# A decoder layer on one core: the q, k and v projections as three F32R products of split halves, and the load of x moved in SyncE's queue

**Profile.** The page is one execution under the profiler, slowest core; times in us unless marked ns, Lnnn a source line. Parts: engine busy times, 40 slices in busy tenths (PEclk is TensorE's granted clock), DMA queues, the critical chain, the costliest instruction groups (busy, mean ns, idle before and its releaser), DMA issues.

```text
span 3204.7 us, 76256 instructions
## 1 busy us (share of the span) xinstructions
PE 3032.4 (95%) x26624; PEld 2397.4 (75%) x26624; DVE 2537.6 (79%) x6901; ACT 1753.8 (55%) x3317; POOL 1254.0 (39%) x1785
## 2 busy tenths in 40 slices
PE   5899999999999999999999999999959999999998
PEld 3667777777777777777777777777639999999998
DVE  3778888888888878888888788878748888888877
ACT  2555566556656655655665566555515445454544
POOL 3333333333333433343333333333314454544544
PEclk8999999999999999999999999999969999999999
DMA  5755565555555654565556555654324433434343
GB/s 87 118 114 105 102 114 111 103 102 114 112 101 105 113 112 99 108 115 107 99 110 118 102 99 108 119 105 94 77 78 146 142 136 128 146 123 146 129 173 131
DMA packets 323388, 364.65 MB, mean 114 GB/s; under 512 B 61886, under 2 KB 289470, under 8 KB 323008
## 3 DMA queue, kind: packets, MB, share of 16 engines
q1 hardware_dynamic: 309616, 325.63, 47.1%
q0 software_dynamic: 12576, 33.64, 3.3%
q10 hardware_dynamic: 816, 0.53, 0.1%
HBM read 146.45 MB, written 44.11 MB: 59 GB/s over the span
## 4 chain that ended last, share of the span: by engine, by line
PE 69%; DVE 13%; issue 8%; POOL 7%; DMA 1%; SPq 1%; ACT 1%; POOLq 0%; DVEq 0%; ACTq 0%
PE psum L665 13%; PE psum L1034 11%; PE psum L1018 10%; PE psum L660 7%; PE psum L764 4%; POOL rows_dram L1680 4%; PE psum L718 3%; PE psum L715 3%; PE psum L751 3%; PE psum L742 3%; PE psum L709 3%; DVE negmax L1270 2%; PE psum L868 2%; PE psum L748 2%; PE psum L766 2%
## 5 line engine op out<-in xcount | busy, mean ns | idle before, releaser
L1087 ACT ACTIVATE PA<-psum 128x512 f32<-128x512 f32 x512 | 306.2, 598 | 379.8 <-PE psum L751 375.8
L1270 DVE TENSOR_REDUCE negmax<-psum 128x2 f32<-128x512 f32 x512 | 344.1, 683 | 106.4 <-PE psum L718 97.2
L1206 ACT ACTIVATE hT_high<-psum,b_sb 128x512 fp32r<-128x512 f32 (+1 forms) x304 | 196.8, 647 | 400.4 <-PE psum L1018 372.8
L1093 ACT ACTIVATE PC<-psum 120x512 f32<-120x512 f32 x512 | 302.9, 594 | 175.3 <-PE psum L844 174.2
L1267 DVE TENSOR_REDUCE negmax<-psum 128x4 f32<-128x512 f32 x256 | 177.0, 691 | 195.0 <-PE psum L718 189.0
L1275 DVE TENSOR_REDUCE cnegmax<-psum 128x4 f32<-128x480 f32 x512 | 318.3, 642 | 10.9 <-PE psum L830 9.2
L1034 PE MATMUL psum<-wo_high,hT_low 128*128 128x256 f32 x1072 | 307.2, 287 | 3.5 <-DVE hT_low L1582 3.5
L1034 PE MATMUL psum<-wo_low,hT_high 128*128 128x256 f32 x1072 | 303.2, 283 | 0.0
L1034 PE MATMUL psum<-wo_high,hT_high 128*128 128x256 f32 x1072 | 303.2, 283 | 0.0
L1582 DVE TENSOR_TENSOR hT_low<-hT,hT_high 128x512 fp32r<-128x512 f32 (+1 forms) x304 | 257.1, 867 | 50.1 <-ACT hT L1207 28.7
L665 PE MATMUL psum<-zT,wqk_sb 128*128 128x256 f32 x1024 | 266.3, 383 | 3.0 <-DVE q_rest L1293 2.2
(11 more groups left out here) (235 smaller groups left out, 8277.5 us busy)
## 6 DMA issues: line engine op xcount, KB each, us to landing
QP<-q_parts SPq DMA_DIRECT2D x384, 128.0 KB
KP<-k_parts SPq DMA_DIRECT2D x384, 128.0 KB, 4.6
QC<-cq_parts SPq DMA_DIRECT2D x384, 128.0 KB, 3.8
w_high<-w_high_dram SPq DMA_DIRECT2D x38, 1024.0 KB
w_low<-w_low_dram SPq DMA_DIRECT2D x38, 1024.0 KB
x_in<-in_x SPq DMA_DIRECT2D x64, 256.0 KB, 4.7
x_res<-in_x SPq DMA_DIRECT2D x64, 256.0 KB, 5.5
x<-x SPq DMA_DIRECT2D x64, 256.0 KB, 5.4
```

The source lines that it names most:

```text
L1087: act.activation(dst, psum[:, ST_BANKS[n % 2], :], ACT.Exp, scale=D ** -0.5).then_inc(exp_done.sem, 1)
L1093: act.activation(PC[0:M, 2 * n:2 * n + 2, :].rearrange("p h n -> p (h n)"), psum[0:M, ST_BANKS[n % 2], :], ACT.Exp, scale=D ** -0.5).then_ ...
L1270: dve.tensor_reduce(negmax[:, 1, h:h + 2], bank.rearrange("p (h k) -> p h k", h=2), AX_X, ALU.max).then_inc(max_done.sem, 1)
```

**Timings so far.**

- median of three executions: 3206.54 us (3200.3 to 3207.85)
- the profiled execution, its own time: 3206.65 us
- its span (first to last instruction): 3204.7 us
- PE clock granted, mean: 0.983 of full speed
- busy share of PE, PEld, DVE, ACT, POOL: 95%, 75%, 79%, 55%, 39%
- instructions: 76256

**Computes.**

```
x = x + attention(layernorm(x))          # 16 heads of 16, causal, with bias
x = x + cross_attention(layernorm(x), ctx)
x = x + ffn(layernorm(x))                # top-1 of 4 experts, 256 -> 1024 -> 256
```

```
qkv = jnp.einsum('btc,oc->bto', x, W) + b        # x: after the layernorm, W: 768 x 256
q, k, v = jnp.split(qkv, 3, axis=-1)
```

**Patch.**

1. The weights of q and k (`wqk_sb`) and of v (`wv_sb`) become a high and a low half in F32R, made once at the start: ACT rounds the high halves, the DVE subtracts. The PE waits for `wqkv_low_made`.
2. `zT` becomes `zT_high` (ACT, as before, but in F32R) and `zT_low`, which the DVE makes from PSUM and `zT_high` in slot 13 (`subtract_high_z`). `project_q` waits for it.
3. Each projection has six F32R matmuls (three per 128 inputs) in place of two of fp32 (`project_split`).
4. In SyncE's list `load_x` goes from behind the high part of k to behind its low part.

```diff
@@ SyncE, body
                 if runs(i, 0):
                     pack(i, par, K_PARTS, 0, k_parts, k_high, k_packed, KP, st_made)
-                if runs(i, -2) and begun(i):
-                    load_x(i + 2, par)
                 if runs(i, 0):
                     pack(i, par, K_PARTS, 1, k_parts, k_mid, k_packed, KP, st_made)
                     pack(i, par, K_PARTS, 2, k_parts, k_low, k_packed, KP, st_made)
+                if runs(i, -2) and begun(i):
+                    load_x(i + 2, par)
@@ PE
+            def project_split(bank, lhs, rhs, width, m):
+
+                products = [(a, z) for kc in range(KC) for a, z in ((lhs(kc, m)[1], rhs(kc)[0]), (lhs(kc, m)[0], rhs(kc)[1]), (lhs(kc, m)[0], rhs(kc)[0]))]
+                for n, (a, z) in enumerate(products):
+                    last = pe.matmul(psum[:, bank, m * width:(m + 1) * width], a, z, start=(n == 0), stop=(n == len(products) - 1))
+                return last
...
             def project_q(b, m):
                 if m == 0:
-                    pe.wait_ge(zT_copied.sem, zT_copied.value(b))
-                last = project(7, lambda kc, m: wqk_sb[:, kc, m * P:(m + 1) * P], lambda kc: zT[:, kc, :], T, m)
+                    pe.wait_ge(zT_low_made.sem, zT_low_made.value(b))
+                last = project_split(7, lambda kc, m: w_halves(kc, slice(m * P, (m + 1) * P)), z_halves, T, m)
...
-            pe.wait_ge(wqk_by_dim, 2 * KC)
+            pe.wait_ge(wqkv_low_made, 2 * KC + 1)
@@ ACT
-                        copy_z(i + 1, xT_made, v_made, zT, 7, zT_copied)
+                        copy_z(i + 1, xT_made, v_made, zT_high, 7, zT_copied)
...
+            copy(wv_high[:], wv_in).then_inc(wqk_by_dim, 1)
@@ DVE
+            def subtract_high_z(b):
+                dve.wait_ge(zT_copied.sem, zT_copied.value(b))
+                dve.tensor_tensor(zT_low[:].rearrange("p c n -> p (c n)"), psum[:, 7, :], zT_high[:].rearrange("p c n -> p (c n)"), ALU.subtract).then_inc(zT_low_made.sem, 1)
...
+                    if n == 13 and runs(i, -1):
+                        subtract_high_z(i + 1)
...
+            for kc in range(KC):
+                for w in range(2):
+                    dve.wait_ge(wqk_by_dim, 2 * kc + w + 1)
+                    dve.tensor_tensor(wqk_low[:, kc, w * C:(w + 1) * C].rearrange("p (c d h) -> p c d h", c=KC, d=D),
+                                      wqk_in[:, kc, w * C:(w + 1) * C].rearrange("p (h c d) -> p c d h", c=KC, d=D),
+                                      wqk_high[:, kc, w * C:(w + 1) * C].rearrange("p (c d h) -> p c d h", c=KC, d=D), ALU.subtract).then_inc(wqkv_low_made, 1)
+            dve.wait_ge(wqk_by_dim, 2 * KC + 1)
+            dve.tensor_tensor(wv_low[:], wv_in, wv_high[:], ALU.subtract).then_inc(wqkv_low_made, 1)
```

More of the change, by code:

```diff
@@ L133, in decoder_kernel @@
         minus_half = sb("minus_half", [P, TS])
-        wqk_sb = sb("wqk_sb", [P, KC, 2 * C])
-        wv_sb = sb("wv_sb", [P, KC, C])
+        wqk_high = sb("wqk_high", [P, KC, 2 * C], F32R)
+        wqk_low = sb("wqk_low", [P, KC, 2 * C], F32R)
+        wv_high = sb("wv_high", [P, KC, C], F32R)
+        wv_low = sb("wv_low", [P, KC, C], F32R)
         bqk_sb = sb("bqk_sb", [P, 2 * KC])
@@ L177, in decoder_kernel @@
         z = during_attention("z", [P, NT, C])
-        zT = during_attention("zT", [P, KC, T])
+        zT_high = during_attention("zT_high", [P, KC, T], F32R)
+        zT_low = during_attention("zT_low", [P, KC, T], F32R)
         q_parts = during_attention("q_parts", [P, 3, KC * T], BF16)
@@ L250, in decoder_kernel @@
         bias_by_dim = cz[0:1].rearrange("p t c -> p (t c)")
+        wv_in = PA[:].rearrange("p h n -> p (h n)")[:, KC * 2 * C:KC * 3 * C].rearrange("p (c n) -> p c n", c=KC)
         wq_in = PC[:].rearrange("p h n -> p (h n)")[:, 0:KC * C].rearrange("p (c n) -> p c n", c=KC)
@@ L339, in decoder_kernel @@
         wqk_by_dim = semaphore("wqk_by_dim")
+        wqkv_low_made = semaphore("wqkv_low_made")
         wq_by_dim = semaphore("wq_by_dim")
@@ L374, in decoder_kernel @@
         zT_copied = signal("zT_copied", 1)
+        zT_low_made = signal("zT_low_made", 1)
         q_high = signal("q_high", 1)
@@ L459, in _ @@
             ] + [(bias_row[:, n * P:(n + 1) * P], bqkT[:, n].unsqueeze(0)) for n in range(2 * KC)] + [
-                (wv_sb[:], wqkvT[:, 2 * C:3 * C].rearrange("(c p) n -> p c n", p=P)),
+                (wv_in, wqkvT[:, 2 * C:3 * C].rearrange("(c p) n -> p c n", p=P)),
                 (bv_sb[:], bv.broadcast_to([P, C])),
@@ L666, in project, with w_halves, z_halves @@
                 return last
+            def project_split(bank, lhs, rhs, width, m):
[3 more added lines that the diff above has]
+                return last
+            def w_halves(kc, cols):
+                return wqk_high[:, kc, cols], wqk_low[:, kc, cols]
+            def z_halves(kc, rows=slice(0, T)):
+                return zT_high[:, kc, rows], zT_low[:, kc, rows]
             def turn_z(b, bank, src, ready, made):
@@ L685, in project_k @@
                     pe.wait_ge(q_rest_made.sem, q_rest_made.value(b))
-                last = project(7, lambda kc, m: wqk_sb[:, kc, C + m * P:C + (m + 1) * P], lambda kc: zT[:, kc, :], T, m)
+                last = project_split(7, lambda kc, m: w_halves(kc, slice(C + m * P, C + (m + 1) * P)), z_halves, T, m)
                 if m == KC - 1:
@@ L692, in project_v @@
                 for t in range(NT):
-                    last = project(6, lambda kc, m: zT[:, kc, m * P:(m + 1) * P], lambda kc: wv_sb[:, kc, :], C, t)
+                    last = project_split(6, lambda kc, m: z_halves(kc, slice(m * P, (m + 1) * P)), lambda kc: (wv_high[:, kc, :], wv_low[:, kc, :]), C, t)
                 last.then_inc(v_made.sem, 1)
@@ L1179, in _ @@
                 for w in range(2):
-                    copy(wqk_sb[:, kc, w * C:(w + 1) * C].rearrange("p (c d h) -> p c d h", c=KC, d=D),
+                    copy(wqk_high[:, kc, w * C:(w + 1) * C].rearrange("p (c d h) -> p c d h", c=KC, d=D),
                          wqk_in[:, kc, w * C:(w + 1) * C].rearrange("p (h c d) -> p c d h", c=KC, d=D)).then_inc(wqk_by_dim, 1)
+            copy(wv_high[:], wv_in).then_inc(wqk_by_dim, 1)
             act.wait_ge(bias_turned, 1)
```

**Predicted.** The PE was taken as the suspected bound, waiting 55.7 us at slot 8 for the last pack, with the DVE's chain leading elsewhere. 3206.6 - 46 + 21 + 2 = 3183.6, then -2: forecast 3182 us, 8-in-10 range 3156 to 3201.

**Outcome.** New time over old: 0.9897, so faster.

The changed kernel takes 3173.37 us (median of six runs, 3167.62 to 3174.83), the kernel before 3206.76 us in its six. The ratio is 0.9897 (95% interval 0.9886 to 0.9909), so it is 33.4 us faster, well beyond the 9.6 us that a measurement of this kernel can tell. The forecast was 3182 us and 24.6 us faster. The profiled execution took 3172.88 us, its span is 3170.9 us.

What follows compares the result with a forecast made beforehand.

Steps and rivals of the forecast that it cites:

- A: The forecast itself: packs land earlier, slot 8's wait nearly goes, rz stands in the way; 3170 to 3193, chance 0.60.
- The queue (-46): SyncE's load_x behind the six packs: last pack lands 1.25 us earlier, slot 8's wait shrinks, saving 46 us.
- C: Rival at SyncE's queue: the move gives only one transfer's issue, 0.6 us; 3198, up to 3203; chance 0.16.
- D: Rival at SyncE's queue: last pack lands as late as before, the subtraction's cost stands alone; 3230, chance 0.07.
- The products at 0.12 us: PE projections: six F32R products 0.12 us apart, 0.72 in place of 0.86 us, 0.14 less per call.
- E: Rival on the PE: products run at an fp32 pass's 0.216 us, a call takes 1.30 us; 3216, chance 0.03.
- The subtraction and `rz` (+21): DVE's slot 13 subtraction takes 0.66 us, PE's turn of rz 0.50 late, q(1) returns 0.14: 59 x 0.36 = +21 us.
- B: Rival at rz: its delay costs less than half, shorter products in slots 15 and 16 count; 3146 to 3165, chance 0.14.
- k and v bring nothing: PE: k(0) in slot 19, k(1) in slot 0 and v in slot 2 gain nothing, the DVE's chain leading.
- where I expect nothing to change: Sign of being wrong: a new wait in slots 0 to 7, where no change was expected.
- The start (+2): Kernel start: making weight halves moves the PE's begin from 14.08 to about 17.2, q and k return 0.9 each; +2 us.
- The first and last four sequences (-2): Sequences without rz beside them keep 0.3 to 0.4 us each of their shorter products; -2 us.

Runs made afterwards that it cites:

- queue_only: The kernel before with only load_x moved behind the last pack of k; 3155.96 us, ratio 0.9853 to the kernel before.
- small_load: The changed kernel with the load split: 16 of 128 partitions at the old place, 112 behind the last pack; 3173.18 us, ratio 0.9910 to the kernel before.
- dead_subtraction: Kernel before with load_x moved, plus slot 13's DVE subtraction into an unread tile the PE awaits before q; products stay fp32; 3175.8 us, ratio 0.9915.
- rz_later: The changed kernel with the PE's turn of rz moved from slot 15 to behind q(1) in slot 16; 3138.29 us, ratio 0.9797 to the kernel before.
- products_only: The changed kernel with load_x back at its old place behind the high part of k; 3213.91 us, ratio 1.0033 to the kernel before.
- v_one_product: The changed kernel with only the high x high product in project_v, 8 of 12 matmuls left out; 3169.02 us, ratio 0.9893 to the kernel before.
- w1_split_early: Kernel before with load_x moved, and POOL's split of a piece of w1 put ahead of its root for rz; 3158.3 us, ratio 0.9861.

**Why the prediction was right.**

The forecast was 3182 us with A's own range 3170 to 3193; measured were 3173.37. The sign, the cause and the way were those of A. One term was too large, and how closely another was met is in part luck.

**The queue (-46): right.** `queue_only` has -46.6. The packs waited for the load's service in the queue: the stretch from the third landing to the last shrank by 1.18 us where 1.25 was taken, `small_load` took the issue out of the question, and C (0.6 us, 3198) and D (3230) fell with it. The changed profile was to have under 12 us of waits at slot 8, and has 13.1. It was also to have the last pack 1.2 us sooner behind the first one's issue, and that is 0.98: the term stood on a move of 1.25 and on two estimates (5 us of rest, a tenth taken off), and that it met 46.6 so closely is in part luck. The estimate from the Trainium skill, DMA: Bandwidth & Descriptors (Specifications), 0.60 us for these bytes, was half of what the landings show.

**The products at 0.12 us: right.** A call takes 0.12 x 6 = 0.72 us in place of 0.86. E fell: products 0.21 us apart are there only at the start, where the fp32 passes were slow before as well (3.78 us for 8 passes, where 4 take 0.86 from start to start in slot 15):

```profile
20.61 0.41 PE L678 MATMUL psum<-zT_high,wqk_high 128*128 128x256 f32 x1
20.82 0.41 PE L678 MATMUL psum<-zT_high,wqk_low 128*128 128x256 f32 x1
```

The trace of the changed kernel has no record of the granted clock before 28.58 us (a view of that stretch prints 1.00 for lack of one) and the full level (2.4 GHz) from there; the products start 0.213 us apart up to 28.58 and 0.116 to 0.122 from 28.70. The slow pace is nearly twice the fast one, as at the low level (1.2 GHz), and it ends where the record of the full level begins.

The Trainium skill, TensorE: Matmul & The Clock Gate (Back-to-back issue gap), had given an estimate of 109 ns for 256 columns, by the formula that the section has for a single matmul. In the rows from 1011.86 to 1012.45 are five steps, 118 ns each; the trace doesn't agree with the estimate, and the forecast that went by rows was not made 4 us lower for it.

**The subtraction and `rz` (+21): right in its way, too large in its size.** The step that failed is "Everything behind it on the DVE is 0.66 late". `rz` ended 0.44 late behind `x`, for two reasons. The subtraction costs 0.60 from start to start and not 0.66: that is 0.06. And it moved `rz` out of the stretch in which POOL read its weights, which made its first half 0.16 shorter. The slack of 0.22 and the 0.06 from the release to the PE's start were right (0.05 here, from 1013.26 to 1013.31), so by the prediction's own sum the PE was 0.44 + 0.06 - 0.22 = 0.28 late, 0.27 by the medians, and not 0.50. Behind that the stop costs a little more, 0.33 from slot 17 on by `dead_subtraction`, and q(1) gave 0.14 back: slot 17 is 0.19 late and the turn of `cz` 0.20, where 0.36 was predicted. That makes 0.20 x 59 = 12 us and not 21. B asked for a delay of less than half: 0.20 is still over half of 0.36, and B's 0.29 us of gain a sequence did not come in, since a wait for `rz` was left. It is what `rz_later` reached.

**k and v bring nothing: right, but not where it was seen to be.** The prediction said that k(0) stands behind the DVE's wait and gives nothing. The PE does get its 0.16 us at k(0) and 0.25 at k(1) and v. It loses them at the turn of `cz`, and so the profile has 24.8 us of waiting for `V` in slots 0 to 7, "where I expect nothing to change". The prediction had named a new wait there as a sign of being wrong, and it came. What was wrong is the picture of slots 0 to 7: in the changed kernel the PE does not follow the DVE there step by step, it runs ahead and is stopped at one place. The sum is not touched by it, but a reader of the waits alone would take 24.8 us for a loss: in `products_only` the same row stands with a kernel that is 11 us slower, and in `v_one_product` 51 us more of such waits stand in a kernel that is no slower.

**The start (+2): 1.3 too small.** The PE begins at 17.42 (17.2 predicted). The first slot 8 stands at 36.73 before, 38.88 after, which is 2.15 later; with the load at its old place it is 40.01, so that the start of the products costs 3.3 and the moved load gives 1.1 of it back.

**The first and last four sequences (-2): half of it.** From the slot 8 of sequence 0 to that of sequence 4 it is 118.56 us in `queue_only` and 117.37 in the changed kernel, 1.2 less. The last four turns of `rz` stand in steps without a projection, so there is no shorter product to keep.

Sum with what was measured: -46.6 + 12 + 3.3 - 1.2 = -32.5, and 33.4 were measured; the two differ by less than the intervals allow.

**What to carry to other kernels.**

- A DMA queue is read by its landings: count the bytes that stand ahead of the piece that someone waits for. Moving one load of 256 KB behind the packs that the PE waits for was worth 46.6 us here, the shorter products 16 at best, and it was a change of two lines.
- A cheaper computation that brings a helper instruction on another engine is first a delay of whatever is queued behind the helper there. Look for the first thing the fast engine wants of it (`rz` here), and put other work of the fast engine in between: with the turn of `rz` one call later the same products went from a loss of 14 us to a gain of 16.
- A new row in the list of waits is not a loss by itself, and a loss need not have a row: `dead_subtraction` lost 20 us with 0.6 us of waits for `rz`. Compare starts relative to a fixed point of the sequence: they show where time is won and where it is given back.

**What the runs showed of the hardware that was not expected.**

- **DVE and POOL on SBUF.** A half of `rz` (128x256, from SBUF to SBUF) takes 0.405 us alone and up to 0.580 beside `w_rest` of POOL, which has both inputs in SBUF; `w1_split_early` took the overlap away and the length with it. The Trainium skill, SBUF — State Buffer (SBUF: two separate sides), says that GpSimd and a DVE instruction in a 2-port perf mode share one pair of ports, that it is an exclusive lock and that the later one is fully blocked. The trace agrees that they collide, and not with the size: `rz` began 0.03 us behind `w_rest` and 0.42 before its end; blocked to there it would have taken 0.42 + 0.40 = 0.82 us, and it took at most 0.58. How long POOL really held the ports isn't shown, since the profile's spans on POOL are rough.
- **What a load of 256 KB costs in the queue.** 1.18 us, by the mean of the landings behind it (4.25 against 3.07 us for three packs); a pack of 128 KB takes 3.07 / 3 = 1.02 us there. So a pack costs nearly as much as a load of twice the bytes. Both go in packets of 1 KB; a pack is written into 16 partitions and the load into 128. Whether that is the reason was not tried.
